# Layer 1 of a four-layer graph network: attention times h1 first, W behind it, logits as row sums

**Profile.** The page is one execution under the profiler, slowest core; times in us unless marked ns, Lnnn a source line. Parts: engine busy times, 40 slices in busy tenths (PEclk is TensorE's granted clock), DMA queues, the critical chain, the costliest instruction groups (busy, mean ns, idle before and its releaser), DMA issues.

```text
span 298.1 us, 7304 instructions; the slowest of 8 cores (296.3 to 298.1 us)
## 1 busy us (share of the span) xinstructions
PE 291.0 (98%) x2433; PEld 269.8 (91%) x2433; DVE 244.1 (82%) x905; ACT 193.0 (65%) x630; POOL 72.5 (24%) x98
## 2 busy tenths in 40 slices
PE   8999899999999999999999999999999999999995
PEld 3698799999999999989999999999999999989895
DVE  2699899999989998898998626898997868648994
ACT  1546865789757884794659662955865785428671
POOL 2101112324461043023413041613120334400001
PEclk9999999999999999999999999999999999999999
DMA  5955451200010000020000000100000001100002
GB/s 138 287 160 146 62 166 35 56 18 20 0 40 0 2 18 3 4 70 2 18 3 36 2 0 2 54 2 0 8 31 2 0 2 38 36 2 0 2 3 71
DMA packets 14895, 11.49 MB, mean 39 GB/s; under 512 B 2949, under 2 KB 13962, under 8 KB 14858
## 3 DMA queue, kind: packets, MB, share of 16 engines
q1 hardware_dynamic: 14858, 11.03, 13.2%
HBM read 8.93 MB, written 2.10 MB: 37 GB/s over the span
## 4 chain that ended last, share of the span: by engine, by line
PE 87%; DVE 5%; DMA 3%; ACT 1%; issue 1%; POOL 1%; SPq 1%; DVEq 0%; ACTq 0%
PE ps L1561 77%; PE ps L1864 5%; PE ps L1575 3%; DMA x<-x 3%; POOL rstd L365 1%; DVE stats L943 1%; DVE hn L956 1%; PE ps L1732 1%; PE ps L1693 1%; ACT area_a L664 1%; PE ps L1671 1%; DVE ot_lo L1165 0%; DVE h_lo L967 0%; SPq L266 0%; DVE edge L1015 0%
## 5 line engine op out<-in xcount | busy, mean ns | idle before, releaser
L365 POOL TENSOR_TENSOR rstd<-veps,expo 128x2 f32<-128x2 f32 x32 | 25.3, 791 | 107.7 <-DVE veps L951 107.6
L664 ACT ACTIVATE area_a<-ps,row_max 128x128 f32<-128x128 f32 x128 | 45.5, 404 | 8.4 <-DVE row_max L1143 8.4
L1143 DVE CUSTOM_DVE_ANT_0 ps<-penalty,ps 128x128 f32<-128x128 f32 x128 | 32.4, 325 | 2.0 <-PE ps L1561 2.0
L664 ACT ACTIVATION_READ_ACCUMULATOR area_a<-ps,row_max 128x1 f32 x128 | 31.1, 244 | 0.0
L943 DVE BATCH_NORM_STATS2 stats<-x 128x6 f32<-128x256 f32 x64 | 23.8, 413 | 4.5 <-DMA x<-x 4.3
L1561 PE MATMUL ps<-k_lo,h_hi 128*128 128x256 f32 (+1 forms) x96 | 27.0, 292 | 0.1
L404 POOL TENSOR_TENSOR x_biased<-x,bias_rows 128x512 f32<-128x512 f32 x8 | 10.6, 1323 | 63.7 <-DVE x L1174 48.4
L1561 PE MATMUL ps<-k_hi,h_hi 128*128 128x256 f32 (+1 forms) x96 | 26.1, 282 | 0.0
L1160 DVE TENSOR_TENSOR area_b<-ps,bias_T 128x512 f32<-128x512 f32 x32 | 21.3, 683 | 3.9 <-PE ps L1864 3.7
L1561 PE MATMUL ps<-k_hi,h_lo 128*128 128x256 f32 (+1 forms) x96 | 24.2, 294 | 0.0
L1153 DVE TENSOR_TENSOR area_a<-area_a,inv_exps 128x512 f32<-128x512 f32 x32 | 22.0, 690 | 0.3
(11 more groups left out here) (167 smaller groups left out, 929.5 us busy)
## 6 DMA issues: line engine op xcount, KB each, us to landing
x<-x SPq DMA_DIRECT2D x8, 256.0 KB, 3.6
out_x<-x SPq DMA_DIRECT2D x8, 256.0 KB, 2.2
area_a<-l_wqkv SPq DMA_DIRECT2D x3, 512.0 KB, 7.2
adj_ij<-adj SPq DMA_DIRECT2D x8, 128.0 KB, 5.5
adj_ji<-adj_t SPq DMA_DIRECT2D x8, 128.0 KB, 2.3
area_b<-l_wk SPq DMA_DIRECT2D x3, 256.0 KB, 7.3
area_c<-l_w SPq DMA_DIRECT2D x2, 256.0 KB, 8.5
area_c<-l_wout SPq DMA_DIRECT2D x1, 512.0 KB, 7.4
```

The costliest lines, as they stand in the source:

```text
L365: gp.tensor_tensor(rstd[k][n % 2][:, :], veps[k][n % 2][:, :], expo[:, :], ALU.pow).then_inc(sem[f"rstd{k}"], 1)
L664: e = act.activation(half(exps, q)[:, i, :], bank(f"dots{q}", n)[:, i * N:(i + 1) * N], ACT.Exp, bias=half(row_max, q)[:, i:i + 1], scale= ...
L1143: last = dve.tensor_tensor_reduce(out=scores, in0=penalty[n % 2][:, q // 2, :], in1=scores, scale=1.0, scalar=CAP, op0=ALU.add, op1=ALU.mi ...
```

**Old kernel.**

| what | value |
|---|---|
| median of 3 runs (range) | 300.03 us (299.74 to 301.29) |
| profiled execution: its time, its span on the slowest core | 299.88 us, 298.1 us |
| spans of the eight cores | 296.3 to 298.1 us |
| granted TensorE clock, mean of each core | 0.999 to 1.0 |
| busy share: TensorE, VectorE, ScalarE, GpSimd | 98%, 82%, 65%, 24% |
| share of the chain that ended last: TensorE, VectorE, DMA | 87%, 5%, 3% |
| TensorE matmuls in the span | 2433 |

**Computes.**

```python
h = jnp.maximum(_layernorm(x, axis=-1), 0.0)
Wh = jnp.einsum('bsi,io->bso', h, W)
Wh1 = Wh @ a[:256, :]
Wh2 = Wh @ a[256:, :]
e = leaky_relu(Wh1 + swapaxes(Wh2, 1, 2), 0.2)
attention = softmax(where(adj > 0.5, e, NEG_INF), axis=1)
x = x + elu(jnp.einsum('bst,bto->bso', attention, Wh))
```

**Patch.** W loses its two extra columns. h1 is no longer transposed: ScalarE writes relu of the normalized x1 with nodes on partitions, VectorE multiplies it with the two broadcast rows W a and sums along the row, and TensorE multiplies it by the attention, which gives the product already transposed (Z1). Z1 is then split and multiplied with W. hn1 gets two buffers, a new buffer holds the row sums' products. The rows W a are made once by four 256-column products. The warm-up has 12 products in place of 13, the others are placed singly. Step lists of all engines and the PSUM banks are new.

```diff
-    WARM_UP = 13
+    WARM_UP = 12
 # ScalarE
-            def f_h1(n):
-                again(act, "WH", n, 1)
-                act.wait_ge(*upto("T_h1", n))
-                act.activation(h1_hi[:, :, :, :], bank("T_h1", n), ACT.Relu).then_inc(sem["h1_hi"], 1)
-            def f_wh(n):
-                ...
-                for g in range(G):
-                    last = copy(wh[:, g, :], bank_of("WH", n, g)[:, 0:D])
-                last.then_inc(sem["wh"], 1)
+            def f_apply1(n):
+                again(act, "Z1", n, 2)
+                act.wait_ge(*upto("shift1", n))
+                for g in range(G):
+                    act.activation(hn1[n % 2][:, g, :], x1(n)[:, g, :], ACT.Relu, bias=shift[1][:, n % 2, g:g + 1],
+                                   scale=rstd[1][n % 2][:, g:g + 1]).then_inc(sem["hn1"], 1)
+            def f_z1(n):
+                again(act, "H_PRIME", n, 1)
+                act.wait_ge(*upto("Z1", n))
+                copy(z1_hi[:, :, :], bank("Z1", n)).then_inc(sem["z1_hi"], 1)
 # VectorE
-            def f_apply1(n):
-                again(dve, "T_h1", n, 1)
-                norm_apply(1, x1(n), n)
-            def f_h1_lo(n):
-                dve.wait_ge(*upto("h1_hi", n))
-                lo_relu(bank("T_h1", n), h1_hi, h1_lo, "h1_lo")
+            def f_z1_lo(n):
+                dve.wait_ge(*upto("z1_hi", n))
+                dve.tensor_tensor(z1_lo[...], bank("Z1", n), z1_hi[...], ALU.subtract).then_inc(sem["z1_lo"], 1)
             def f_wh_logits(n):
                 ...
                 for g in range(G):
-                    last = dve.tensor_copy(wh_logits[:, g, :], bank_of("WH", n, g)[:, D:EXT])
+                    dve.wait_ge(sem["hn1"], n * G - (G - 1 - g))
+                    for k in range(2):
+                        last = dve.tensor_tensor_reduce(out=product[:, g, k, :], in0=hn1[n % 2][:, g, :], in1=att1_rows[:, k, :], scale=1.0,
+                                                        scalar=0.0, op0=ALU.mult, op1=ALU.add, accum_out=wh_logits[:, g, k:k + 1])
                 last.then_inc(sem["wh_logits"], 1)
 # TensorE
             def attention1(**after):
                 ...
-                attention_columns(bank("att1", 1), w1_t, 2).then_inc(sem["att1_cols"], 1)
+                for k in range(2):
+                    for c in range(C):
+                        last = mm(bank("att1", 1)[:, k * D:(k + 1) * D], vec[:, c, 2 + k:3 + k].broadcast_to([P, P]), w1_t[:, c, :],
+                                  start=(c == 0), stop=(c == C - 1))
+                last.then_inc(sem["ATT1"], 1)
-            def f_transpose1(n, /, **after):
-                free(after)
-                transposes(bank("T_h1", n), 1, n).then_inc(sem["T_h1"], 1)
             def f_attend1(n, /, **after):
                 ...
                 for g in range(G):
-                    last = mm(bank("H_PRIME", n)[:, g * D:(g + 1) * D], edge1[:, g, :], wh[:, g, :])
-                last.then_inc(sem["H_PRIME"], 1)
+                    for c in range(C):
+                        at = (c * G + g) * N
+                        last = mm(bank("Z1", n)[:, at:at + N], hn1[n % 2][:, g, c * P:(c + 1) * P], edge1[:, g, :])
+                last.then_inc(sem["Z1"], 1)
             def products1(n):
-                return [as_stationary(bank_of("WH", n, g)[:, 0:EXT], g, h1_hi, h1_lo, "w1") for g in range(G)]
+                return [as_stationary(bank("H_PRIME", n)[:, g * D:(g + 1) * D], g, by_pair(z1_hi), by_pair(z1_lo), "w1") for g in range(G)]
 # the start of two queues: SyncE (loads)
             load_x(1)
             load_columns()
             load_wv_t()
+            load_w1_t()
             load_weight("k2")
+            load_x(2)
             load_weight("k1")
-            load_x(2)
+            load_x(3)
             ...
 # and TensorE
-            keep_clock(WARM_UP)
-            ...
-            keep_clock(3)
             ...
+            keep_clock(1, WARM_UP)
+            attention_constant()
+            keep_clock(2, 1)
+            keep_clock(3, 1)
+            f_transpose0(1)
+            attention0()
+            attention1()
+            keep_clock(4, 1, c0=1)
+            f_hop2_hi(1)
+            ...
```

More of the change, by code:

```diff
@@ L82, in build @@
         h0_lo = slots("h0_lo", 2, [P, C, G, N], f32r)
-        h1_hi = sb("h1_hi", [P, C, G, N], f32r)
-        h1_lo = sb("h1_lo", [P, C, G, N], f32r)
+        hn1 = slots("hn1", 2, [P, G, D])
+        product = sb("product", [P, G, 2, D])
+        z1_hi = sb("z1_hi", [P, C, G * N], f32r)
+        z1_lo = sb("z1_lo", [P, C, G * N], f32r)
+        att1_rows = sb("att1_rows", [P, 2, D])
         h3_hi = sb("h3_hi", [P, C, G, N], f32r)
@@ L775, in _ @@
-            s_exps(2, 1)
-            f_h0(7)
-            s_sup_b(2)
-            s_exps(0, 1)
+            f_agg1(6)
+            f_apply2(3)
+            f_exp_adj(3)
+            s_sup_b(2)
+            f_exp1(4)
+            s_exps(3, 1)
+            s_exps(2, 1)
+            f_z1(4)
+            s_exps(1, 1)
+            f_h0(7)
+            s_v(1)
+            f_zt(3)
+            s_h3(2)
+            s_exps(0, 1)
+            relu_hi(1, 3)
+            f_neg(4)
+            f_elu(4)
+            relu(1, 3)
@@ L792, in _ @@
-            f_exp0(7)
-            f_exp_adj(3)
-            s_k_01(2)
-            f_logits1(5)
-            s_q(2)
-            f_exp1(5)
+            s_exps(0, 2)
             s_ot(0, 1)
             s_ot(1, 1)
+            f_exp1(5)
+            relu_hi(1, 4)
+            f_row_logit(7)
+            relu(1, 4)
+            s_sup_b(3)
+            s_exps(1, 2)
+            s_exps(2, 2)
+            f_z1(5)
+            f_exp0(7)
+            s_exps(3, 2)
+            f_apply1(6)
             f_trans_T(7)
-            s_exps(1, 2)
@@ L821, in _ @@
-            f_elu(6)
-            s_q(3)
-            s_ot(1, 2)
-            s_ot(0, 2)
-            s_exps(2, 3)
+            relu_hi(2, 4)
+            f_h0(8)
+            relu(2, 4)
+            s_k_01(3)
+            f_exp_adj(4)
+            f_logits1(6)
+            s_q(3)
+            f_apply2(5)
+            s_ot(0, 2)
+            s_ot(1, 2)
+            f_exp1(6)
+            s_exps(1, 3)
+            s_exps(2, 3)
+            s_sup_b(4)
             s_exps(3, 3)
             f_zt(5)
+            f_z1(6)
@@ L855, in _ @@
-            s_exps(1, 4)
-            s_exps(3, 4)
-            s_exps(2, 4)
-            relu_hi(2, 6)
-            f_logits1(7)
-            relu(2, 6)
-            f_agg1(8)
-            s_exps(0, 4)
-            s_v(4)
+            s_exps(0, 4)
+            f_apply2(6)
+            f_agg1(8)
+            s_exps(3, 4)
+            f_z1(7)
+            s_sup_b(5)
+            f_zt(6)
+            s_exps(1, 4)
+            s_exps(2, 4)
+            relu_hi(1, 6)
+            relu(1, 6)
+            s_v(4)
@@ L896, in _ @@
+            f_exp_adj(7)
+            s_k_01(6)
+            f_zt(8)
             s_sup_a(7)
             s_exps(0, 6)
-            f_zt(8)
+            s_ot(0, 5)
+            s_ot(1, 5)
+            s_exps(2, 6)
+            s_exps(3, 6)
+            relu_hi(2, 7)
+            relu(2, 7)
             s_exps(1, 6)
-            relu_hi(2, 7)
-            s_exps(2, 6)
-            relu(2, 7)
+            s_v(6)
             relu_hi(1, 8)
             relu(1, 8)
-            s_v(6)
             s_sup_b(7)
@@ L918, in _ @@
             s_v(7)
+            f_exp_adj(8)
             s_exps(0, 7)
@@ new lines, in _ @@
+            f_transition(3)
+            f_stats1(2)
+            f_z1_lo(1)
+            f_h0_lo(4)
+            f_stats0(5)
+            f_pos(1)
+            norm_shift(1, 2)
+            f_x2(1)
+            f_apply0(5)
+            f_stats2(1)
+            f_wh_logits(2)
+            norm_shift(2, 1)
+            f_h0_lo(5)
+            f_hops(3)
+            f_cap(2)
+            f_x1(3)
+            f_transition(4)
+            f_zt_lo(1)
+            f_maxima1(2)
+            f_stats1(3)
@@ L1252, in _ @@
+            low_part("g2", D)
+            f_att1(2)
+            f_stats0(6)
+            y_lo(1, 1)
+            norm_shift(1, 3)
+            low_part("g3", D)
+            f_apply0(6)
+            f_z1_lo(2)
+            f_cap(3)
+            f_transition(5)
+            f_wh_logits(3)
+            f_h0_lo(6)
+            f_pos(2)
+            y_lo(2, 1)
+            f_x2(2)
+            low_part("wk", INNER)
             f_maxima1(3)
@@ L1254, in _ @@
             f_att1(3)
-            f_h0_lo(6)
-            f_wh_logits(4)
+            f_hops(4)
+            norm_shift(2, 2)
             s_x3(1)
             s_stats3(1)
-            norm_shift(2, 2)
+            f_z1_lo(3)
+            s_apply3(1)
+            f_zt_lo(2)
+            f_hops(5)
+            f_x1(4)
+            s_h3_lo(1)
+            f_stats1(4)
+            f_cap(4)
+            f_x1(5)
+            norm_shift(1, 4)
+            f_transition(6)
+            f_stats0(7)
+            y_lo(1, 2)
@@ L1295, in _ @@
```

(342 more changed lines are left out.)

1124 lines of the change are left out of this document (381 added, 743 removed), and 39 rows, old and new, of the table BANK.

**Outcome.** Run time went down by 1.5%.

The changed kernel takes 295.73 us (median of 4, 295.09 to 296.07) where the kernel before takes 300.08 us (median of 4). The ratio is 0.985, with a 95% interval of 0.983 to 0.987: 4.35 us, 1.5%, faster. The forecast was 297.8 us with a range of 295.0 to 302.3 us. All ratios are of executions in which no die ran over 1% longer than the other at a lower clock: left out for that are two of the eleven executions of the kernel with the old work put back (316.3 and 338.0 us) and one of the ten with the attention rows moved back (301.9 us).

A forecast was written before the change was run, and what follows sets the result against it. The prediction took TensorE to bound the kernel, with VectorE close behind up to 60 us. TensorE's terms summed to -2.7 us, plus 0.5 us for new gaps: 300.0 - 2.7 + 0.5 = 297.8 us, range 295.0 to 302.3.

The forecast's parts named there:

- 3.2 us saved by fewer passes: TensorE, each pair: four transposes and two 256-column fp32 products become four 128-column ones, saving 0.4 us a pair, 3.2 in all.
- The attention rows of layer 1 cost 0.75 us more, once: TensorE, layer 1: four 256-column fp32 products, about 1.7 us, replace eight short ones at 0.95 us; 0.75 us back.
- 0.2 us saved by one warm-up product less: TensorE warm-up: one product less saves 0.2 us.
- VectorE gets 11 us more work: VectorE, each pair: two normalizations and two copies go, two shifts and four row sums come; net 1.35 us, 11 in all.
- Later that fits into VectorE's slack: VectorE after 60 us: the added work fits its slack; up to 60 us, with 0.6 us free, not quite.
- 0.5 us for new gaps in the front, from VectorE and the longer chain: TensorE up to 60 us: 0.5 us charged by judgement; layer 1 waits through row sums, softmax, product and split before W.
- the forecast's strongest way to the other side: VectorE already limits the front; 6.8 us of five pairs fall due there; 5 us TensorE gaps give 302.3 us (slower: 0.26).

**Why the kernel became faster, and where the forecast was right and wrong.**

The main cause is that TensorE, busy for 98% of the span, lost fp32 passes. A plain fp32 product shows as two records, a transpose as one, and the forecast counted each as a pass. Four transposes (109 ns each) and two 256-column fp32 products (four records of 216 ns) of each pair became four 128-column fp32 products (eight records of 112 ns), which is 0.4 us less a pair and 3.2 us in eight. With about that much work left out of the kernel before (half of the columns of attention times Wh), and no queue changed, it took 297.0 us, 0.990 of the kernel before. With four transposes a pair put back into the changed kernel it took 298.4 us in place of 295.7 us. So the passes are worth 2.6 to 3.1 us of the 4.35 us. The page "FP8 and Floating Point Precision" of the Trainium skill, section "TensorE Precision Notes", says that true fp32 takes four passes through the array. The trace agrees: a 256-column fp32 product has two records 216 ns apart, 432 ns, four times 256 columns at 2.4 GHz.

Step by step:

- **3.2 us saved by fewer passes.** Right in mechanism and size: 2.6 and 3.1 us in the two runs that tell.
- **The attention rows of layer 1 cost 0.75 us more, once.** Wrong in sign, and the largest of the terms on TensorE that was missed. The four wide products take 1.8 us, close to the 1.7 of the forecast, but they stand near 8.2 us in a wait for the split of the first weight. The short ones of before stood at 16.4 us on the slowest core and took 0.95 us, with a wait of 0.3 us behind them. The first product with that weight starts 0.34 us later on average, and the 1.2 us of the short ones and this wait are gone, so it is about 0.9 us gained in place of 0.75 lost. With the wide ones put back at the place of the short ones, the first product with that weight started no earlier, and a core that kept its full clock ended 1.4 us later. An issue time was priced without asking what the engine would otherwise do there.
- **0.2 us saved by one warm-up product less.** Not found. The start is set by the wait for the first weight, and the single warm-up products that now stand among the later steps take 1.0 us more, part of which TensorE would have waited anyway.
- **VectorE gets 11 us more work.** Mis-sized: its busy time rose by 2.5 us (mean of the cores). The number was a sum of durations, and VectorE's instructions overlap: the durations of all its instructions summed did grow by 8.6 us, and the overlap took 6.1 of them. The row sums last 0.42 us each and start 0.34 us apart, and the accumulator read of one starts with the next:

```profile
27.90 0.42 DVE L1057 CUSTOM_DVE_ANT_0 product<-hn,att_rows 128x256 f32<-128x256 f32 x1
28.24 0.08 DVE L1057 DVE_READ_ACCUMULATOR2_ANT wh_logits<- 128x1 f32 x1
28.24 0.42 DVE L1057 CUSTOM_DVE_ANT_0 product<-hn,att_rows 128x256 f32<-128x256 f32 x1
```

  The Trainium skill, page "VectorE: DVE Perf Modes", section "Two Vector instructions with no wait between them", says: "A held instruction starts only when every earlier Vector instruction has finished." The row sums weren't held in this sense: each started 0.08 us before the one ahead of it had ended.
- **Later that fits into VectorE's slack.** Wrong, and harmless only because the step before it was wrong too. With a reduction of 0.42 us added behind each row sum, VectorE's busy time rose by 10.3 us and the kernel took 304.2 us, 8.4 us more. VectorE was at 84% of the span and yet four fifths of the added work came through: the share is an average. In the changed kernel VectorE was busy from 40 to 100 us for 57.5 of 60 us, and from 225 us to the end for about 50 of 68. Had the change really brought 11 us, 8.5 more than it did, then by the rate of this run (an estimate) it would have taken some 7 us more than it does and been slower than the kernel before, as the forecast's strongest way to the other side had it. That the two errors cancelled is luck.
- **0.5 us for new gaps in the front, from VectorE and the longer chain.** In sum the waits didn't grow: TensorE's fell from 3.8 to 3.1 us (mean of the cores), since a wait of 0.8 us for the logits of the first layer-1 pair, on every core, is gone with the new order. But one new gap came, larger than charged and for another reason. The new load order put the third pair's adjacency behind the masks. Its issue took 5.35 us, four cores waited for it on VectorE, up to 1.9 us, and the two slowest cores lost 1.2 us on TensorE. With the two loads exchanged the kernel took 294.47 us, 1.26 us less.
- **What no step had.** The step between fp32r products fell from 119.0 to 118.1 ns (mean over all eight cores), which over some 1,165 such steps is 1.0 us. Moving the buffers by 32 bytes moves single products by 2 to 3 ns, up or down, and not the sum. Why the mean fell stays open.

So the forecast had the side, the main cause and its size right. By the traces the time came 2.1 us lower because the attention rows were free (1.7 us between +0.75 and -0.9), the steps shorter (1.0 us), the old wait for the logits gone (0.8 us) and VectorE's added work a quarter of the forecast, less the 1.3 us that the masks took and the 1.0 us of the single warm-up products. These terms overlap and no run took the steps or the wait away alone, so how the 1.3 to 1.8 us beside the passes divide isn't settled.

**What to carry to other kernels.**

Where one engine is busy for 98% of the span, count the change in its start-to-start time and expect to get nearly all of it, but price each product by where it stands: in a wait at the start it cost nothing here, and without it the clock fell on several cores. For an engine whose instructions overlap, sum distances between starts and not durations, and don't take its unused share for slack before some work has been added to it. After a reordering, look at the load queue too, because the issue of one load can be held by those ahead of it, and it matters which one that is.

**What the runs showed of the hardware.**

- **Gaps at the start were followed by 10 us at half clock.** With the attention rows moved away, TensorE of core 0 stood still for 0.78 and 0.91 us within 2 us at the start, after 12 warm-up products and some small ones. On it and three more of the eight cores the granted clock was then 0.5 (1.2 GHz) from about 11.2 us for about 10 us. The kernel took 4.4 us more, of which about 1.4 are the moved rows themselves, as a core at full clock shows. Two cores lost the upper level for 3.4 us and two, with somewhat shorter gaps, kept it. The Trainium skill, page "TensorE: Matmul & The Clock Gate", section "What's actually happening", says that the default is the throttled state and that activity releases it, which agrees. In the changed kernel the wide fp32 products fill that place, and in its profiled execution no core fell back at the start. Nor is that certain: with all buffers 32 bytes further and the products at the same place, one core of eight was at 0.5 for 3.4 us from 14.5 us on, behind gaps of 0.29 and 0.54 us.
- **A load's issue can be held for 5 us.** The 128 KB adjacency load took 5.35 us to issue behind two mask loads (one broadcasts 2 KB to all partitions, 256 KB in all, the other loads the same 2 KB transposed), and 0.47 us ahead of them. Which of the two holds it, no run separates.
- **The place of a buffer moves the matmul step.** With every buffer from hn0 on 32 bytes further, the step of the hop products went from 117.3 to 119.2 ns and that of the key products from 118.5 to 116.1 ns.
